# State-space stage: halves for dt and u, two products moved between GpSimd and VectorE, two spreads moved in TensorE's queue, one read one step later

## The edit

dt and u of the next block are made in two halves, in the order dt half 0, u half 0, dt half 1, u half 1, and each half is copied by transfers of its own; the even steps read half 0 and the odd steps half 1. In channel c = 2, where GpSimd also multiplies for the two layer norms, GpSimd makes the input of two steps (8 and 15) where it made four; VectorE makes that of steps 3 and 6. The spread of B rows for steps 4 and 5 moves from step 2 to step 1 of TensorE's queue, that for steps 6 and 7 from step 4 to step 3, and spreads of the own block stand ahead of xproj, of the skip term and of the sums of their step. VectorE reads what bank P holds for the norms and the projection in step 15, where it read it in step 14; bank Q was read in step 15 already. The counts of semaphores follow; they are left out here.

```diff
-POOL_STEPS = (3, 6, 8, 15)
-POOL_AT = (0, 4, 6, 13)
+
+
+POOL_STEPS = ((3, 6, 8, 15), (3, 6, 8, 15), (8, 15), (3, 6, 8, 15))
+POOL_AT = ((0, 4, 6, 13), (0, 4, 6, 13), (6, 13), (0, 4, 6, 13))
...
-        SPREAD_PE = {2: 2, 4: 3, 5: 4, 7: 5, 9: 6, 11: 7, 13: 8, 15: 9}
+        SPREAD_PE = {1: 2, 3: 3, 5: 4, 7: 5, 9: 6, 11: 7, 13: 8, 15: 9}
...
-        YG_DVE, OUT_DVE, REL_DVE, EP_DVE, EQ_DVE = 3, 6, 10, 14, 15
-        LOST_POOL, DT_POOL, U_POOL, ROWS_POOL = 8, 10, 10, 11
+        YG_DVE, OUT_DVE, REL_DVE, EP_DVE, EQ_DVE = 3, 6, 10, 15, 15
+        LOST_POOL, DT_POOL, ROWS_POOL = 8, 10, 11
...
-            def twice(to, src, done):
-                for m in range(NM):
-                    for half in range(2):
-                        sp.dma_start(to[half * HALF:(half + 1) * HALF, :, m, :],
-                                     src[m * HALF:(m + 1) * HALF, :, :]).then_inc(done, 16)
-
-            def dt_twice(g, q):
-                sp.wait_ge(dt_ready, g + 1)
-                twice(dt2[q], dt, dt_ld)
-
-            def u_twice(g, q):
-                sp.wait_ge(u_ready, g + 1)
-                twice(u2[q], u, u_ld)
+            def twice(g, q, hf):
+
+                for to, src, ready, done in ((dt2, dt, dt_ready, dt_ld), (u2, u, u_ready, u_ld)):
+                    sp.wait_ge(ready, 2 * g + hf + 1)
+                    for m in range(NM):
+                        for half in range(2):
+                            sp.dma_start(to[q][half * HALF:(half + 1) * HALF, hf, m, :],
+                                         src[m * HALF:(m + 1) * HALF, hf, :]).then_inc(done[hf], 16)
...
                     if after:
-                        dt_twice(g + 1, 1 - q)
-                        u_twice(g + 1, 1 - q)
+                        twice(g + 1, 1 - q, 0)
+                        twice(g + 1, 1 - q, 1)
                         c_load(g + 1, 1 - q, 0)
-                        b_load(g + 1, 1 - q)
+                        b_load(i, ch + 1, 1 - q)
...
                 s = 2 * kk - 3
-                need(pe, dbx_ready, ND * g + by_dve(s + 1) if kk > 1 else ND * (g - 1) + by_dve(s + NS + 1))
-                mm(bB[kk % 2][:, :], k["sel"][:, kk, :], dbc[q][:, :], start=True, stop=True).then_inc(B_ready, 1)
+                need(pe, dbx_ready, by_dve(i, rel, s + 1) if kk > 1 else by_dve(i, rel - 1, s + NS + 1) if rel or not isinstance(i, int) or i else 0)
+                mm(bB[kk % 2][:, :], k["sel"][:, kk, :], dbc[rel % 2][:, :], start=True, stop=True).then_inc(B_ready, 1)
...
                             conv(i, ch + 1, m)
+                    kk = SPREAD_PE.get(s, -1)
+                    if 0 <= kk < NPAIR:
+                        spread(i, ch, kk)
                     if after and s == XPROJ_PE:
                         xproj(i, ch + 1)
                     if s == D_PE:
@@ -578,13 +588,10 @@
                     for back, t in TOTAL[s]:
                         if before or not back:
                             total(g - back, t)
-                    kk = SPREAD_PE.get(s, -1)
-                    if 0 <= kk < NPAIR:
-                        spread(g, kk, ch % 2)
-                    elif kk >= NPAIR and after:
+                    if kk >= NPAIR and after:
                         if kk == NPAIR:
                             pe.wait_ge(P_free, p_no("xproj", i, ch + 1) + 1)
-                        spread(g + 1, kk - NPAIR, 1 - ch % 2)
+                        spread(i, ch + 1, kk - NPAIR)
...
             def decay(n, s, q, m, g):
-                if s == 0 and m == 0:
-                    act.wait_ge(dt_ld, 64 * (g + 1))
+                if s < 2 and m == 0:
+                    act.wait_ge(dt_ld[s], 64 * (g + 1))
                 need(act, scan_done, NM * (n - 1) + m + 1)
                 A(dA[:, m, :], dt2[q][:, s % 2, m, :], ACT.Exp,
                   scale=k["A"][:, s % 2 * NM + m, s // 2:s // 2 + 1]).then_inc(dA_ready, 1)
...
-            def drive(n, s, ch, g):
-
-                if s == 0:
-                    dve.wait_ge(u_ld, 64 * (g + 1))
-                if s % 2 == 0 or s - 1 in POOL_STEPS:
+            def drive(n, s, i, rel, g):
+
+                if s < 2:
+                    dve.wait_ge(u_ld[s], 64 * (g + 1))
+                if s % 2 == 0 or s - 1 in POOL_STEPS[rel % KT]:
                     dve.wait_ge(B_ready, NPAIR * g + s // 2 + 1)
                 need(dve, scan_done, NM * (n - 1))
-                b = (ND * ch + by_dve(s)) % 2
-                tt(dbx[b][:, :, :], u2[ch % 2][:, s % 2, :, :], bB[s // 2 % 2][:, :].unsqueeze(1).broadcast_to([P, NM, T]),
+                b = by_dve(0, rel, s) % 2
+                tt(dbx[b][:, :, :], u2[rel % 2][:, s % 2, :, :], bB[s // 2 % 2][:, :].unsqueeze(1).broadcast_to([P, NM, T]),
...
-            def step_size(g, i, rel):
+            def step_size(g, i, rel, hf):
                 pool.wait_ge(ln_ready, g + 1)
                 pool.wait_ge(P_free, p_no("dt", i, rel) + 1)
                 pool.wait_ge(Q_free, q_no("dt", i, rel) + 1)
-                tt(dt[:, :, :], dt[:, :, :], lost[:, :, :], ALU.add).then_inc(dt_ready, 1)
-
-            def step_input(g, q):
-                pool.wait_ge(dt_ready, g + 1)
-                need(pool, u_ld, 64 * g)
-                tt(u[:, :, :], dt[:, :, :], xc[q][:, :, :], ALU.mult).then_inc(u_ready, 1)
-
-            def drive(g, q, a):
-                s = POOL_STEPS[a]
+                tt(dt[:, hf, :], dt[:, hf, :], lost[:, hf, :], ALU.add).then_inc(dt_ready, 1)
+
+            def step_input(g, q, hf):
+                pool.wait_ge(dt_ready, 2 * g + hf + 1)
+                need(pool, u_ld[hf], 64 * g)
+                tt(u[:, hf, :], dt[:, hf, :], xc[q][:, hf, :], ALU.mult).then_inc(u_ready, 1)
...
+            def drive(g, i, rel, a):
+                s = POOL_STEPS[rel % KT][a]
                 if a == 0:
-                    pool.wait_ge(b_ld, 32 * len(POOL_STEPS) * (g + 1))
...
+                    pool.wait_ge(b_ld, 32 * by_pool(i, rel, NS))
+                    for hf in range(2):
+                        pool.wait_ge(u_ld[hf], 64 * (g + 1))
+
+                need(pool, scan_done, NM * (NS * g + POOL_STEPS[rel % KT][a - 1] + 1 if a else
+                                            NS * (g - 1) + POOL_STEPS[(rel - 1) % KT][-1] + 1))
+                tt(dbp[:, :, :], u2[rel % 2][:, s % 2, :, :],
                    bq[:, a, :].unsqueeze(1).broadcast_to([P, NM, T]), ALU.mult).then_inc(dbp_ready, 1)
...
                     if after and s == DT_POOL:
-                        step_size(g + 1, i, ch + 1)
-                    if after and s == U_POOL:
-                        step_input(g + 1, 1 - ch % 2)
+                        for hf in range(2):
+                            step_size(g + 1, i, ch + 1, hf)
+                            step_input(g + 1, 1 - ch % 2, hf)
```

More of the change, by code:

```diff
@@ L264, in mamba_stage @@
         cq = [sb(f"cq{j}", [P, CPAIRS, T]) for j in range(2)]
-        bq = sb("bq", [P, len(POOL_STEPS), T])
+        bq = sb("bq", [P, max(len(a) for a in POOL_STEPS), T])
         hc = [sb(f"hc{j}", [P, NM, T]) for j in range(HR)]
@@ L283, in mamba_stage @@
             sem(s) for s in ("abs_ready", "ex_ready", "one_ready", "ln_ready", "lost_ready", "dt_ready"))
-        u_ready, dt_ld, u_ld = sem("u_ready"), sem("dt_ld"), sem("u_ld")
+        u_ready = sem("u_ready")
+        dt_ld, u_ld = ([sem(f"{n}_ld{hf}") for hf in range(2)] for n in ("dt", "u"))
         B_ready, dbx_ready, dbp_ready, dA_ready = (sem(s) for s in ("B_ready", "dbx_ready", "dbp_ready", "dA_ready"))
@@ L336, in mamba_stage, with by_pool, by_dve @@
             [(0, t - 2)] for t in range(6, NS)]
-        ND = NS - len(POOL_STEPS)
-        def by_dve(s):
-            return sum(t not in POOL_STEPS for t in range(s))
+        BLOCK_POOL = sum(len(a) for a in POOL_STEPS)
+        BLOCK_DVE = KT * NS - BLOCK_POOL
+        def by_pool(i, rel, s=0):
+            blocks, c = divmod(rel, KT)
+            return 2 * BLOCK_POOL * i + (BLOCK_POOL * blocks + sum(len(a) for a in POOL_STEPS[:c])
+                                         + sum(t < s for t in POOL_STEPS[c]))
+        def by_dve(i, rel, s=0):
+            blocks, c = divmod(rel, KT)
+            return 2 * BLOCK_DVE * i + (BLOCK_DVE * blocks + sum(NS - len(a) for a in POOL_STEPS[:c])
+                                        + sum(t not in POOL_STEPS[c] for t in range(s)))
         block = ctx.enter_context(nc.Block())
@@ L397, in c_load, with b_load @@
                 spread_rows(cq[part % 2], q, NS + part * CPAIRS, CPAIRS, c_ld[part % 2])
-            def b_load(g, q):
-                need(sp, dbp_ready, len(POOL_STEPS) * g)
-                for a, s in enumerate(POOL_STEPS):
+            def b_load(i, rel, q):
+                need(sp, dbp_ready, by_pool(i, rel))
+                for a, s in enumerate(POOL_STEPS[rel % KT]):
                     spread_rows(bq[:, a:a + 1, :], q, s // 2, 1, b_ld)
-            def twice(to, src, done):
-                for m in range(NM):
```

(98 more changed lines are left out.)

## The program it belongs to

```python
def mamba(x, ...):                       # x: (16, 4096, 128), after the layer norm
    xi, z = split(x @ in_proj_w.T)
    xc = silu(conv_over_4_tokens(xi) + conv_b)
    dt, Bs, Cs = split(xc @ x_proj_w.T)  # 8, 16 and 16 columns
    dt = softplus(dt @ dt_proj_w.T + dt_proj_b)
    A = -exp(A_log)
    def step(h, t):
        h = exp(dt_t[:, :, None] * A) * h + (dt_t * x_t)[:, :, None] * B_t[:, None, :]
        return h, einsum('bds,bs->bd', h, C_t)
    y = scan(step) + xc * D
    return (y * silu(z)) @ out_proj_w.T
```

## The kernel as it stood

| | before |
|---|---|
| time, median of 3 (lowest to highest) | 11161.97 us (11160.57 to 11168.61) |
| profiled execution: time, span | 11163.01 us, 11161.3 us |
| TensorE busy | 9223.0 us (83%) |
| VectorE busy | 9380.1 us (84%) |
| ScalarE busy | 6684.2 us (60%) |
| GpSimd busy | 7987.1 us (72%) |
| granted TensorE clock, share of full | 0.93 |

### Profiler output for the unedited kernel

How to read it: one execution, slowest core, us unless ns; L and a number is a source line. 1 busy time by engine, 2 the same in 40 slices (tenths; PEclk the granted TensorE clock), 3 DMA queues, 4 the chain that set the end, 5 groups by cost and what they waited for, 6 DMA issues and landing times. The chain is left out here.

```text
span 11161.3 us, 125264 instructions
## 1 busy us (share of the span) xinstructions
PE 9223.0 (83%) x28836; PEld 3747.7 (34%) x28836; DVE 9380.1 (84%) x9102; ACT 6684.2 (60%) x10154; POOL 7987.1 (72%) x4118
## 2 busy tenths in 40 slices
PE   3788888888888888888888888888868999999997
PEld 1222222222222222222222222222225555555554
DVE  5999899998999889999999999998966777777775
ACT  3677667666677766767667776766743333333332
POOL 2888888888888888888888888888862333333332
PEclk9899999999999999999999999999989999999998
DMA  5343433434333343343434334343330011011010
GB/s 171 84 103 90 100 96 94 108 96 102 92 95 98 92 101 92 98 105 94 103 91 103 93 92 102 92 105 98 97 93 17 25 29 28 25 29 28 25 28 20
DMA packets 525406, 902.30 MB, mean 81 GB/s; under 512 B 65400, under 2 KB 203808, under 8 KB 522400
## 3 DMA queue, kind: packets, MB, share of 16 engines
q1 hardware_dynamic: 524576, 893.08, 31.6%
HBM read 545.76 MB, written 75.50 MB: 56 GB/s over the span
## 5 line engine op out<-in xcount | busy, mean ns | idle before, releaser
L956 POOL TENSOR_TENSOR hc<-h,cq 128x1024 f32<-128x1024 f32 x2048 | 4801.8, 2361 | 774.2 <-DVE h L814 620.3
L704 ACT ACTIVATE dA<-dt,A 128x512 f32<-128x512 f32 x4096 | 2782.1, 687 | 2327.1 <-DVE h L814 2286.2
L814 DVE TENSOR_TENSOR_SCAN h<-dA,state,dbx 128x512 f32<-128x512 f32 x3072 | 3731.7, 1266 | 275.6 <-ACT dA L704 272.8
L564 PE MATMUL yp<-hc,both 128*64 128x512 f32 x8192 | 2253.9, 646 | 972.9 <-POOL hc L956 972.1
L796 DVE TENSOR_TENSOR dbx<-u,bB 128x1024 f32<-128x1024 f32 x1536 | 1872.0, 1219 | 348.0 <-PE bB L554 210.1
L814 DVE TENSOR_TENSOR_SCAN h<-dA,state,dbp 128x512 f32<-128x512 f32 x1024 | 1255.5, 1268 | 91.4 <-POOL dbp L946 91.4
L946 POOL TENSOR_TENSOR dbp<-u,bq 128x1024 f32<-128x1024 f32 x512 | 1207.4, 2358 | 156.4 <-DVE h L814 98.2
L564 PEld LDWEIGHTS yp<-hc,both 128*64 128x64 f32 x8192 | 451.9, 139 | 2550.6 <-POOL hc L956 1673.1
L554 PE MATMUL bB<-dbc,sel 128*128 128x512 f32 x2048 | 1299.1, 720 | 3.4 <-DVE dbx L796 3.4
L1906 POOL TENSOR_TENSOR a_X<-a_X,a_qn 128x512 f32<-128x512 f32 x128 | 208.1, 1657 | 918.8 <-PE a_bc L1280 797.7
L1916 POOL TENSOR_TENSOR a_half<-a_l 128x256 f32<-128x256 f32 x256 | 188.4, 736 | 854.2 <-DVE a_l L1777 854.2
(11 more groups left out here) (244 smaller groups left out, 14393.2 us busy)
## 6 DMA issues: line engine op xcount, KB each, us to landing
cq<-cd SPq DMA_DIRECT2D x1024, 256.0 KB, 4.0
bq<-cd SPq DMA_DIRECT2D x1024, 128.0 KB, 4.2
dt<-dt SPq DMA_DIRECT2D x512, 256.0 KB, 4.4
u<-u SPq DMA_DIRECT2D x512, 256.0 KB, 4.8
xs<-in_x_dram SPq DMA_DIRECT2D x16, 2048.0 KB, 7.8
xn<-in_x_dram SPq DMA_DIRECT2D x32, 1024.0 KB, 5.4
xr<-in_x_dram SPq DMA_DIRECT2D x32, 1024.0 KB, 5.3
x<-xr SPq DMA_DIRECT2D x32, 1024.0 KB, 5.7
```

Source lines behind the costliest of these rows:

```text
L564: ins = mm(yp[m * HALF:(m + 1) * HALF, s % 2, :], k["both"][:, :], hc[s % HR][:, m, :], start=False, stop=(s >= NS - 2))
L704: A(dA[:, m, :], dt2[q][:, s % 2, m, :], ACT.Exp, scale=k["A"][:, s % 2 * NM + m, s // 2:s // 2 + 1]).then_inc(dA_ready, 1)
L814: nc.vector.tensor_tensor_scan(h[s % HR][:, m, :], dA[:, m, :], src[:, m, :], start, ALU.mult, ALU.add).then_inc(scan_done, 1)
L956: tt(hc[s % HR][:, :, :], h[s % HR][:, :, :], cq[part % 2][:, kk % CPAIRS, :].unsqueeze(1).broadcast_to([P, NM, T]), ALU.mult).then_inc(hc ...
```

## Forecast, written ahead of the run

VectorE was taken to set the state-space stage's pace. Savings of 190 (bB), about 45 (halves), 15 (mean) and 10 (products) summed to near 260 us; with a quarter to a third returning, 185 remained: 10,977 us, range 10,890 to 11,085.

## Measured

Run time went down by 0.64%.

The changed kernel takes 11095.05 us, the median of 4 runs (11084.77 to 11101.37), where the kernel before took 11165.29 us, also of 4 (11160.57 to 11169.95). The ratio is 0.9936, with a 95% interval of 0.9919 to 0.9953: 70 us faster, where 185 us were forecast. The time lies 10 us above the top of the stated range.

A forecast was written before the change was run, and what follows sets the result against it.

The forecast's parts named there:

- the 260 that the prediction added up: Sum in us, for the state-space stage, of 190 for bB, about 45 for halves, about 15 for mean, about 10 for products.
- 190 of the 210 us of waiting for the spread B rows (bB): VectorE's bB wait in the state-space stage: two spreads per block moved into TensorE's idle time take 190 of 210 us off.
- a quarter to a third: Share of the near 260 us saving expected to come back as other VectorE waits, leaving 185 us.
- GpSimd's next product and ScalarE's dA: Results that closely follow VectorE; a VectorE arriving sooner would wait for them, giving back a quarter to a third.
- 12.6 us for the mean in half of the stage: VectorE's wait for the LayerNorm mean in a 4000 us window, about half of the stage.
- the later read of P: Reading the LayerNorm mean one step later on VectorE was to save about 15 us.
- The two products that went from GpSimd to VectorE: In 32 LayerNorm channels, 64 products add 78 us to VectorE and clear most of 91 us waiting; nets about 10.
- The halves: First half of u starts its copy one half-product or two earlier, saving VectorE about 45 us of waiting.

## Review

### Why the prediction was wrong

The direction was right and the size was not: 70 us of the 185 that were forecast.

The main cause: the time that the change took off VectorE earlier in a block came back at the block's end, as a wait for the norm and projection matmuls in banks P and Q. VectorE waited 53 us for these banks before the change and 286 us after it, in either case without some 33 us at the stage's very end. Those matmuls stood in TensorE's queue behind the sum of the hc of step 11, which GpSimd delivers only when it has made dt and u for the next block. With nothing but these matmuls moved one step ahead in the queue, the changed kernel took 10852.4 us in place of 11095.1; the same move without the change took 11187.4 us, where the kernel before took 11165.3. So the change was worth 335 us where that wait was out of the way, and 70 us where it stood. The waits tell the same: the change took 392 us off (the spread B rows 179, GpSimd's products 78, dA 75, the copy of u 60) and added 78 us of products, which nets 314 us, more than the 260 that the prediction added up; 233 us came back before the reads of P and Q, and 28 in smaller waits. By this count 53 us are left, where 70 were measured.

Point by point:

- The prediction took 190 of the 210 us of waiting for the spread B rows (bB) off. That was right as a wait: it fell from 207 to 28 us. As time it was wrong by itself: with the earlier spreads alone the kernel took 11158.1 us, within the measurement's uncertainty of before.
- The step that failed is that "a quarter to a third" of the freed time would come back (it was about four fifths, 261 of 314 us), and that it would come back as waits for "GpSimd's next product and ScalarE's dA". Those two fell, from 91 to 13 us and from 271 to 196. What rose was a wait that the prediction knew only as 12.6 us for the mean in half of the stage: the read of what TensorE leaves in P and Q. It was small because VectorE came just late enough, not because those matmuls had time to spare. In two blocks of the kernel before, P was done 0.1 and 1.1 us ahead of its read, and Q 0.4 and 0.6 us. A wait that is removed ahead of such a meeting point only moves to it.
- The prediction gave the later read of P 15 us, by the wait that it would save in the kernel before. With that read alone put back into step 14, the changed kernel took 11152.6 us: without the later read 58 of the 70 us are lost. Its worth came from the wait that the rest of the change had made, which grew from 286 to 340 us without it.
- The two products that went from GpSimd to VectorE were put at a net of 10 us. With all four back on GpSimd the kernel took 11124.4 us, so they were worth 29 us: the mechanism was right and its size was not. The prediction set 91 us of waiting for GpSimd against 78 us of added work; with the products back on GpSimd that wait rose by 93 us, and the one for the spread B rows by 36 as well.
- The halves were given 45 us, and as a wait they did more: the 60 us for the copy of u are gone, where the earlier spreads without the halves left 72. What the halves are worth in time alone was not tried.
- A second cost was not foreseen. TensorE stands longer ahead of the hc of step 11: 5.76 us in place of 2.80 in the blocks shown, and 3.4 to 5.4 us in nearly all blocks with the earlier spreads alone, so these are part of the reason. Its granted clock behind it was 0.63 in place of 1.00, and the sum, spread and projection took 8.6 us in place of 5.6. What the clock adds to the wait stays open: a run that kept TensorE busy there with extra matmuls brought the clock back, but they held up the sum by 3.4 us, and the kernel took 11163.1 us. The place in the queue is enough to end the wait: with the matmuls one step ahead, the first projection still took over 5 us in about half of the blocks, and the reads did not wait.
- Not tried: letting GpSimd make the hc of step 11 ahead of dt and u.

### What to carry to other kernels

Before you add up the waits that a change removes, walk on along the engine's own instructions to the next one that reads another engine's result, and look at how long before the read that result is done. If it is done just in time, the freed time ends there, and that result must come earlier too. In an in-order queue, an instruction whose inputs are ready should stand ahead of one that waits for a slow engine: here moving two groups of matmuls by one step was worth 243 us, and it cost 23 us until the change had made the other engine early.

### What the runs showed of the hardware that was not expected

- After TensorE had stood 5.76 us, its granted clock was 0.63 over the next 8.6 us; after 2.80 us in the kernel before it was 1.00 over the next 5.6. The length of one idle time does not tell it alone: in the same block of the kernel before, 3.31 us of idle time up to 4162.65 had 0.63 behind it over 4.55 us. Taking work away ahead of a wait may so make the work behind it slower.
- Sixteen pieces of a 64x64 matmul, all into partitions 0 to 63 of one bank, took 7.08 us, 0.44 us each; four pieces of the sums of hc, two for each half of the partitions, took 1.08 us, 0.27 us each. The estimate of 4.3 us for the filler came from the latter; what makes the difference was not tried.
- The copies of dt and u landed 4.4 and 4.8 us after their issue (median) at 256 KB, and 2.3 us at 128 KB, with twice as many of them.
